# Attention output projection in bf16 high and low parts instead of fp32

### Which function is being tuned?

```python
qkv = x @ W_qkv.T                      # 4096 x 256 -> 4096 x 768
q = softmax(q, axis=-1) * 16 ** -0.5   # per head of 16
k = exp(k)
# context and sum of keys over all earlier buckets of 64 tokens
den = einsum('bhnsd,bhnd->bhns', b_q, b_k_cumsum)
attn = einsum('bhnsd,bhnde,bhns->bhnse', b_q, context, 1 / maximum(den, 1e-6))
y = layernorm(x + attn.reshape(B, T, 256) @ W_out.T)   # the projection of this change
logits = y @ router_w.T + router_b     # top 2 of 8 experts
out = layernorm(y + shared_ffn(y) + sum_of_two_experts(y))
```

### What does the change do?

The output projection is the sum of three products of bf16 parts (high by high, high by low, low by high), two matmuls of 256 columns each, in place of two fp32 matmuls that the hardware runs in four passes. ScalarE's evacuation of the transposed attention now writes the high part in bf16; a new VectorE operation subtracts it from the fp32 values in PSUM and writes the low part. VectorE splits the weights once, at the start, after the three loads of the semaphore `s_w0` (output weights, router weights, biases).

```diff
@@ -49,7 +49,7 @@
 ALL_W = (EXPERTS + 1) * EW
 W_CHUNKS = TILES
 CHUNK = ALL_W // W_CHUNKS
-REGION = 13424 + 512
+REGION = 13424 + 1024
 SCRATCH = 8192
 NEG = -0.5
 EPS = 1e-5
@@ -139,9 +139,10 @@
         mc = [carve("A", KC * NW).rearrange("p (g n) -> p g n", g=KC) for _ in range(2)]
         attn_at = at["A"]
         attn = [carve("A", D) for _ in range(2)]
-        attnT = [carve("A", D) for _ in range(2)]
+        attnT = [carve("A", 2 * D, HALF).rearrange("p (l n) -> p l n", l=2) for _ in range(2)]
         s = [carve("A", D) for _ in range(2)]
         x2T = carve("A", D)
+        wout_s = [carve("A", KC * D, HALF).rearrange("p (c n) -> p c n", c=KC) for _ in range(2)]
         qmax = carve("A", HEADS)
         den = carve("A", HEADS)
         rden = carve("A", HEADS)
@@ -201,7 +202,7 @@
         s_num, s_attnT, s_wo = sem("s_num"), sem("s_attnT"), sem("s_wo")
         s_x2T, s_lg = sem("s_x2T"), sem("s_lg")
 
-        s_ekz, s_shift = sem("s_ekz"), sem("s_shift")
+        s_ekz, s_shift, s_woh, s_aTl = sem("s_ekz"), sem("s_shift"), sem("s_woh"), sem("s_aTl")
         s_qmax, s_qsub, s_mask, s_den, s_attn = sem("s_qmax"), sem("s_qsub"), sem("s_mask"), sem("s_den"), sem("s_attn")
         s_res, s_st, s_mv, s_x2, s_lgo = sem("s_res"), sem("s_st"), sem("s_mv"), sem("s_x2"), sem("s_lgo")
 
@@ -542,7 +543,7 @@
                     mm.then_inc(s_eqT, 1)
                 if live(t, 2):
                     wait(pe, s_attn, t - 1)
-                    wait(pe, s_aTe, t - 2)
+                    wait(pe, s_aTl, t - 2)
                     for g in range(KC):
                         mm = pe.transpose(ATT[:, g * P:(g + 1) * P], attn[k % 2][:, g * P:(g + 1) * P], ident)
                     mm.then_inc(s_attnT, 1)
@@ -575,11 +576,13 @@
                 if live(t, 2):
                     if isinstance(t, int) and t == 2:
                         pe.wait_ge(s_w0, 48)
-                    wait(pe, s_aTe, t - 1)
+                        pe.wait_ge(s_woh, 2)
+                    wait(pe, s_aTl, t - 1)
                     wait(pe, s_res, t - 2)
-                    for g in range(KC):
-                        mm = pe.matmul(WO[:, 0:D], attnT[k % 2][:, g * P:(g + 1) * P], wout[:, g, :],
-                                       start=(g == 0), stop=(g == KC - 1))
+                    for n, (ap, wp) in enumerate(terms):
+                        for g in range(KC):
+                            mm = pe.matmul(WO[:, 0:D], attnT[k % 2][:, ap, g * P:(g + 1) * P], wout_s[wp][:, g, :],
+                                           start=(n == 0 and g == 0), stop=(n == len(terms) - 1 and g == KC - 1))
                     mm.then_inc(s_wo, 1)
                 if not live(t, 0):
                     turn_x2(t, k)
@@ -680,7 +683,7 @@
                 if live(t, 2):
                     wait(act, s_attnT, t - 1)
                     wait(act, s_wo, t - 3)
-                    act.activation(attnT[k % 2], ATT[:, 0:D], ACT.Copy).then_inc(s_aTe, 1)
+                    act.activation(attnT[k % 2][:, 0, :], ATT[:, 0:D], ACT.Copy).then_inc(s_aTe, 1)
                 if live(t, -1):
                     split_x(t + 1, (k + 1) % BT if isinstance(t, int) else k + 1)
                 if live(t, 0):
@@ -811,6 +814,11 @@
                     wait(dve, s_rstd, t - 2)
                     wait(dve, s_x2h, t - 4)
                     dve.tensor_scalar(shift[o], mv[o][:, 0:1], rstd[o], -1.0, ALU.mult, ALU.mult).then_inc(s_shift, 1)
+                if live(t, 2):
+
+                    wait(dve, s_aTe, t - 1)
+                    dve.tensor_tensor(attnT[k % 2][:, 1, :], ATT[:, 0:D], attnT[k % 2][:, 0, :], ALU.subtract)\
+                        .then_inc(s_aTl, 1)
                 if live(t, 1):
 
                     wait(dve, s_num, t)
@@ -858,6 +866,10 @@
                 for g in range(KC):
                     dve.tensor_scalar(mc[j][:, g, CW:NW], mask[:, P:CW], GUARD, None, ALU.mult)
             dve.tensor_copy(ident_h[:], ident)
+            dve.wait_ge(s_w0, 48)
+            dve.tensor_copy(wout_s[0], wout).then_inc(s_woh, 1)
+            dve.wait_ge(s_woh, 1)
+            dve.tensor_tensor(wout_s[1], wout, wout_s[0], ALU.subtract).then_inc(s_woh, 1)
             dve.memset(zero[:], 0.0).then_inc(s_init, 1)
             steps_A(dve, step)
 
```

### What does the profiler show before the change?

How to read it: one execution, slowest core, us unless ns; L and a number is a source line. 1 busy time by engine, 2 the same in 40 slices (tenths; PEclk the granted TensorE clock), 3 DMA queues, 4 the chain that set the end, 5 groups by cost and what they waited for, 6 DMA issues and landing times.

```text
span 865.0 us, 23569 instructions
## 1 busy us (share of the span) xinstructions
PE 798.8 (92%) x7068; PEld 680.7 (79%) x7069; DVE 387.4 (45%) x1004; ACT 517.8 (60%) x1127; POOL 300.6 (35%) x316
## 2 busy tenths in 40 slices
PE   5999999997999639999999999999999999998782
PEld 3777777775999629999999999999999999977672
DVE  4676666665533203333333333333333333466766
ACT  5778778875566316666666666666666666654541
POOL 3888888872577730000000000000000000277774
PEclk9999999997999959999999999999999999999997
DMA  7777777763566231211122121212212113356763
GB/s 240 254 234 250 262 252 232 256 213 122 168 218 217 94 121 47 60 59 61 60 61 60 57 57 57 60 61 61 61 61 61 61 61 110 99 177 200 218 178 116
DMA packets 86642, 114.44 MB, mean 132 GB/s; under 512 B 8912, under 2 KB 73936, under 8 KB 86608
## 3 DMA queue, kind: packets, MB, share of 16 engines
q1 hardware_dynamic: 80464, 97.24, 35.4%
q0 software_dynamic: 6144, 16.79, 6.2%
HBM read 68.90 MB, written 45.09 MB: 132 GB/s over the span
## 4 chain that ended last, share of the span: by engine, by line
PE 70%; POOL 15%; issue 9%; DVE 3%; DMA 2%; ACT 1%; POOLq 0%; DVEq 0%; SPq 0%
PE bank L617 24%; PE bank L640 24%; PE bank L521 7%; POOL slot_rows_split L1103 7%; POOL region L1125 6%; PE bank L512 4%; PE bank L581 3%; PE bank L571 2%; PE bank L598 2%; PE bank L552 1%; PE bank L532 1%; POOL region L1132 1%; POOL zero L1125 1%; PE bank L541 1%; PE bank L547 1%
## 5 line engine op out<-in xcount | busy, mean ns | idle before, releaser
L751 ACT ACTIVATE region<-bank,b 128x256 f32<-128x256 f32 x440 | 207.3, 471 | 251.5 <-PE bank L617 195.9
L640 PE MATMUL bank<-weights,region 128*128 (+1 forms) x2640 | 299.5, 273 | 14.2 <-DVE region L967 14.2
L617 PE MATMUL bank<-region,weights 128*128 128x256 bf16 x2640 | 300.2, 274 | 2.3 <-ACT region L731 2.3
L640 PEld LDWEIGHTS bank<-weights,region 128*128 128x128 bf16 x2640 | 254.8, 98 | 47.3 <-DVE region L967 17.0
L617 PEld LDWEIGHTS bank<-region,weights 128*128 (+1 forms) x2640 | 259.5, 98 | 34.3 <-issue 2.8
L967 DVE TENSOR_TENSOR region<-region 128x512 bf16<-128x512 f32 x220 | 151.6, 692 | 258.5 <-ACT region L739 258.5
L1095 POOL COPY region<-slot_i 128x8 int32 (+1 forms) x16 | 3.5, 218 | 456.8 <-DMA slot_out_rows<-region 437.4
L739 ACT ACTIVATE region<-region 128x512 bf16<-128x512 f32 x220 | 136.9, 622 | 1.7
L521 PE MATMUL bank<-region 128*128 128x512 bf16 (+1 forms) x384 | 69.1, 330 | 7.6 <-DMA const<-in_const 7.6
L1066 POOL TENSOR_TENSOR weights<-region,weights 128x1152 f32 (+1 forms) x32 | 76.1, 2377 | 0.0
L984 DVE TENSOR_TENSOR region<-bank,region 128x256 f32<-128x256 f32 x78 | 29.5, 419 | 98.0 <-PE bank L640 98.0
(11 more groups left out here) (106 smaller groups left out, 618.0 us busy)
## 6 DMA issues: line engine op xcount, KB each, us to landing
region<-in_ffn SPq DMA_DIRECT2D x32, 576.0 KB, 4.1
slot_rows_split<-zero SPq DMA_DIRECT2D x32, 312.0 KB, 4.0
region<-slot_rows_split SPq DMA_DIRECT2D x39, 256.0 KB
slot_out_rows<-region SPq DMA_DIRECT2D x39, 256.0 KB, 2.2
region<-in_b SPq DMA_DIRECT2D x39, 128.0 KB, 3.4
region<-in_xT SPq DMA_DIRECT2D x16, 256.0 KB, 4.2
region<-in_x SPq DMA_DIRECT2D x32, 128.0 KB, 4.1
token_rows_split<-region SPq DMA_DIRECT2D x32, 128.0 KB, 3.8
```

Source lines behind the costliest of these rows:

```text
L617: mm = pe.matmul(H[f % 4][:, 0:TILE], weights(part * ALL_W + c * FF + f * P, P), XT[p][:, xpart * KC + c].rearrange("p h n -> p (h n)"), s ...
L640: mm = pe.matmul(Y[h][:, 0:D], src[:, f, h * P:(h + 1) * P], w2, start=(f == 0 and part == 0 and src is hh), stop=(f == FC - 1 and src is hl))
L751: act.activation(hf[f // 2 % 2][:, f % 2 * TILE:(f % 2 + 1) * TILE], H[f % 4][:, 0:TILE], ACT.Gelu_apprx_tanh, bias=bias).then_inc(s_g, 1)
```

### What were the times without the change?

| What | Value |
|---|---|
| Median of 3 runs | 868.32 us |
| The profiled execution's own time | 866.81 us |
| Its span in the trace | 865.0 us |
| TensorE busy | 798.8 us (92%) |
| VectorE busy | 387.4 us (45%) |
| ScalarE busy | 517.8 us (60%) |
| GpSimd busy | 300.6 us (35%) |
| 50 to 110 us: TensorE, VectorE, ScalarE, GpSimd busy | 59.76, 40.73, 48.42, 50.22 us |
| Granted TensorE clock from 20 to 170 us | 1.00 |
| Last of the small loads at the start (biases) issued at | 4.00 us |

### What happened to the run time?

New time over old: 1.0064, so slower.

The changed kernel takes 874.71 us (median of 5 runs, 874.46 to 875.07) against 868.62 us before: ratio 1.0064, 95% interval 1.0048 to 1.0079. It is slower by about 6 us. The span of the profiled execution went from 865.0 to 872.4 us, 7.4 us more: the profiled execution of the kernel before (866.81 us) is 1.8 us faster than the median of its kernel.

The account below looks back on a forecast made before the run. The prediction took TensorE alone to set the attention stage's pace, one tile every 5.7 us. It summed -5.1 (full steps) + 0.4 (end) + 2.3 (start) = -2.4 us to 865.9 us, range 861.8 to 869.4 us.

Parts of the forecast that it names:

- TensorE alone sets the pace, so a shorter projection shortens the step: Attention stage, full steps: chain runs through TensorE alone, 5.7 us per tile; projection 0.20 us shorter, 0.17 us gained per step.
- Part of the gain is lost at the context's fp32 weights and at the mask: After the output projection: context's weight load partly shows and waits for VectorE's mask, leaving 0.17 of 0.20 us per step.
- The forecast's slower case: Mask and weight load leave 1 us of gain, start costs 3 us, end 0.5: 870.8 us; chance of slower 0.16.
- The start costs 2.3 us: Before the first query maximum: VectorE waits for three loads until 10.4 us, then splits weights; everything moves some 2.3 us.
- The new operation costs nothing in a full step: VectorE's new operation, about 0.42 us, fits before the denominators' copy, where VectorE idles 1.14 us; no cost per full step.
- The end costs 0.4 us once: Behind the last full step no projection work hides the new VectorE operation: some 0.4 us once.

### Why was the prediction wrong?

The forecast was 865.9 us, slightly faster, from three terms: 5.1 us gained in 30 full steps, 2.3 us lost at the start, 0.4 us lost at the end. Measured were 874.71 us against 868.62. Both losses had the right sign and were too small, and the gain did not come.

**Main cause of the outcome.** The change delays both ends of the attention stage, by 3.76 us ahead of the first numerator (the matmul of the attention's numerator) and 2.26 us behind the last one, and gains next to nothing in the 31 steps between (0.59 us). With the weights split in the first step the kernel took 871.19 us, with the low part ahead of the shift in the last two steps 871.28 us, and with both 869.65 us, the time of the kernel before (869.00 us beside it; ratio 1.0003, 0.9991 to 1.0014).

**"TensorE alone sets the pace, so a shorter projection shortens the step": wrong.** The projection itself shrank as forecast, from 0.86 to 0.65 us. The forecast took 0.17 us per step from that; the period stayed at 5.73 us. A closed chain of exactly that length (each piece waits for the one before it, and the last for the first of the next step) runs beside TensorE's own work and does not contain the output projection: query projection, maximum and subtraction on VectorE, exponential, two evaluations of the normed rows, two of the keys and the values on ScalarE, next context matmul, next query projection. The timeline of the kernel after shows it without a gap:

```profile
113.86 0.42 DVE L800 TENSOR_REDUCE region<-bank 128x16 f32<-128x256 f32 x1 [0.49 <-PE bank L522]
...
114.33 0.42 DVE L803 TENSOR_TENSOR region<-bank,region 128x256 f32<-128x256 f32 x1
...
114.78 0.42 ACT L692 ACTIVATE region<-region 128x256 f32<-128x256 f32 x1 [1.08 <-DVE region L803]
...
115.10 0.59 ACT L701 ACTIVATE region<-region 128x256 f32<-128x256 f32 x1
...
115.60 0.59 ACT L703 ACTIVATE region<-region 128x256 bf16<-128x256 f32 x1
...
116.09 0.36 ACT L710 ACTIVATE region<-bank 64x256 f32<-64x256 f32 x1
...
116.47 0.38 ACT L711 ACTIVATE region<-bank 64x256 f32<-64x256 f32 x1
...
116.88 0.38 ACT L712 ACTIVATE region<-bank 128x256 f32<-128x256 f32 x1
...
117.38 0.53 PEld L513 LDWEIGHTS bank<-region 128*128 128x128 f32 x4 [0.32 <-DVE region L781]
```

The kernel before has the same chain; its two ends in the timeline:

```profile
110.45 0.42 DVE L797 TENSOR_REDUCE region<-bank 128x16 f32<-128x256 f32 x1 [0.30 <-PE bank L521]
...
113.46 0.38 ACT L709 ACTIVATE region<-bank 128x256 f32<-128x256 f32 x1
...
113.96 0.53 PEld L512 LDWEIGHTS bank<-region 128*128 128x128 f32 x4 [0.23 <-DVE region L778]
```

From the query maximum (113.86) to the context's weight load (117.38) it takes 3.52 us. From one such load (111.64) to the next maximum (113.86) it takes 2.22 us. Together that is 5.74 us. In the kernel before the same two stretches take 3.51 us (110.45 to 113.96) and 2.22 us (113.96 to 116.18, the next maximum).

The proof is a move of the keys and the values ahead of the normed rows on ScalarE, with no work added or removed: the period fell from 5.73 to 5.57 us in the changed kernel (869.09 us), and from 5.73 to 5.64 us in the kernel before (866.22 us). So TensorE had 0.1 us of slack per step even before, though the chain of waits showed it as all TensorE and the engine was busy for 59.76 of 60 us. The ends of matmuls are modelled: four passes of the old projection were drawn from 113.10 over 1.03 us, to 114.13, and the next context matmul already began at 113.99. The Trainium skill, in Perfetto Trace Analysis, section on the Tensor Engine Instruction, says that the profiler estimates a matmul's end rather than observing it; the overlap of these rows agrees.

The waits named the wrong cause too. The context's load is put down to the mask (L781), which was ready at 117.16, 0.22 us earlier. The values (L712) were ready at 117.26, and the load followed after 0.12 us, the distance at which ScalarE's results reach TensorE elsewhere in this trace (14.69 to 14.82). Where the mask does release the load, it takes 0.04 to 0.05 us.

**"Part of the gain is lost at the context's fp32 weights and at the mask": named as a risk, and real, but second in line.** The forecast's slower case had them take back nearly all of the gain; nearly all was lost, but to the chain above. With the chain through ScalarE shortened in both kernels, the projection and the next context matmul take 1.27 against 1.32 us: the change then gains 0.05 of its 0.20 us there, and 0.07 in the period (5.57 us against 5.64).

**"The start costs 2.3 us": the delay was right, the sum too small.** The three loads landed at 10.58 us (forecast 10.4), and the first query maximum moved from 9.88 to 12.33 us, 2.5 us; the first context matmul began 2.16 us later. Left out was that TensorE comes slow out of the pause: it was idle for 3.23 us, the granted clock fell to 0.50, the 1.2 GHz level, and the context matmul took 1.24 instead of 0.70 us, the next twelve projections 2.80 instead of 1.95. From the context matmul to the numerator that is 1.60 us more, and makes the delay 3.76 us; with the weights split in the first step the whole kernel took 3.5 us less. The matmuls were slow in all three traces with a pause of 2.66 us or more, but also in two of the five with one of 1.37 us, as told in the last section: the pause is not their only cause. The Trainium skill, in TensorE: Matmul & The Clock Gate, section What's actually happening, gives the gate two states, 1.2 GHz and 2.4 GHz; the 0.50 after the pause agrees.

**"The new operation costs nothing in a full step": right.** It took 0.41 us, and VectorE's idle time ahead of the denominators' copy fell from 1.14 to 0.81 us.

**"The end costs 0.4 us once": wrong in kind.** It cost 2.26 us, from the last numerator to the first transpose of the experts. The forecast counted the length of the operation, not its place. VectorE takes its work in order; the low part stands behind the shift (a small operation of the layer norm), the shift waits for GpSimd's power (the reciprocal deviation), and that stands behind the low rows and sums of the tile before. In a full step all this is done in time. In the last steps it is not: the low part began at 199.49 us, 1.82 us after its own input was ready. Put ahead of the shift there, it began 0.04 us after its input, the stretch took 12.33 instead of 15.00 us, and the kernel 871.28 us. Of these 2.67 us, 0.81 lie behind the start of the last projection, where the clock counts: after TensorE's pause of 2.88 us it stood at 0.50 and the six matmuls took 1.46 us, after one of 1.10 us at 1.00 and they took 0.83. The Trainium skill's page Perfetto Trace Analysis, same section, calls the queues of VectorE, ScalarE and GpSimd strictly first in, first out; the trace agrees.

### What carries over to other kernels?

Before shortening an instruction of the engine that looks full, find the matmul of a step whose input comes from another engine just in time (here the context's), and follow that input backwards over the other engines to the same matmul one step earlier. If that closed chain is as long as the period, next to nothing will be gained, and a busy share of 99% with modelled ends does not rule it out. Reordering the work of the other engines in that chain comes first (here it took 2.7 us off the old kernel, with no work removed). Count an added operation by its place: ahead of the loop it delays everything and may let TensorE's clock fall, and behind an operation that waits for a slow engine it inherits that wait when the pipeline drains.

### What did the runs show of the hardware that was not expected?

TensorE ran slowly at the start in executions whose records have its clock at 1.00. In the changed kernel with the weights split in the first step and the low part ahead of the shift at the end, the chain shows:

```profile
13.15 1.24 PE bank L513 x4
14.39 0.43 PE bank L542 x2
14.82 2.72 PE bank L522 x12
17.54 0.65 PE bank L572 x8
```

These are the lengths of the low level (1.24 against 0.70, 0.43 against 0.22), and the stretches from 12 to 18 us all show 1.00. It cost this execution 2.0 us. TensorE's pause ahead of these matmuls was 1.37 us, as long as in the kernel before, where they took 0.70, 0.22 and 1.95 us. The kernel before with keys and values first on ScalarE had the same (context matmul 1.25 us, numerator at 18.08), and so had the changed kernel with only the low part moved (1.25 us after a pause of 2.66, all records at 1.00). The first twelve projections took 3.6 to 4.1 us in all eight traces, at a recorded 1.00 too. The Trainium skill, in TensorE: Matmul & The Clock Gate, section Seeing it yourself, warns that clock records can be unreliable; here the durations say so. What sets it is open. It may be a part of why the kernel before scatters from 866.54 to 871.22 us over 31 runs; but a long pause does not end the scatter, for the changed kernel stayed within 0.6 us over 5 runs, and with only the low part moved, which keeps the pause, it went from 868.90 to 872.82 us over 10.

The first expert tile after the scatter took between 6.71 and 7.89 us over the eight traces: 6.77 and 6.84 us in the two with the fp32 projection, 6.71 to 7.89 in the six with the bf16 one. In all of them TensorE had paused for 20.3 to 20.5 us shortly ahead of it; what makes the difference is open.
